# Graph attention with residual and layer norm: outputs scaled and added on VectorE, another order on ScalarE, masks made between the halves of a row

**Trace summary.** One profiled execution on the slowest core, in us unless ns is written; L12 is line 12 of the kernel. 1 busy time (PEld: TensorE's weight loads), 2 busy tenths in 40 slices (PEclk: granted clock), 3 DMA queues, 4 the chain that ended last, 5 costly groups with the idle time before them and its releaser, 6 DMA issues.

```text
span 3074.7 us, 76698 instructions
## 1 busy us (share of the span) xinstructions
PE 2756.5 (90%) x19430; PEld 2106.0 (68%) x19430; DVE 2199.5 (72%) x6108; ACT 2519.0 (82%) x4198; POOL 1588.3 (52%) x1074
## 2 busy tenths in 40 slices
PE   7975878787878899999999899999998989999997
PEld 4433656565666677777777677777776767766776
DVE  4434656565667678888888688888887777777775
ACT  3544767676777789999999799999998899998897
POOL 0004666665666545555555355555554455555554
PEclk8987989898989999999999899999999999999999
DMA  5898989898989998888888988888889878777775
GB/s 161 285 357 217 229 214 216 220 231 204 233 219 236 227 216 183 182 180 181 181 181 193 228 184 183 181 181 181 184 181 235 184 158 174 153 159 157 173 153 105
DMA packets 1242316, 607.26 MB, mean 198 GB/s; under 512 B 1106336, under 2 KB 1172896, under 8 KB 1236384
## 3 DMA queue, kind: packets, MB, share of 16 engines
q1 hardware_dynamic: 1226272, 535.49, 78.6%
q0 software_dynamic: 16000, 71.31, 7.0%
HBM read 237.50 MB, written 96.47 MB: 109 GB/s over the span
## 4 chain that ended last, share of the span: by engine, by line
PE 53%; SPq 10%; issue 9%; DMA 7%; POOL 6%; ACT 4%; DVE 2%; POOLq 0%; DVEq 0%; ACTq 0%
PE ps_s L855 11%; PE ps_s L860 11%; PE ps_oy L909 9%; PE ps_t L876 9%; SPq L660 8%; PE ps_oy L885 5%; PE ps_oy L894 5%; PE ps_oy L918 3%; DMA stage<-in_adj_dram 3%; POOL part L755 2%; ACT part L969 1%; DMA total<-y_scr 1%; ACT row_f L954 1%; DMA out_dram<-total 1%; POOL total L782 1%
## 5 line engine op out<-in xcount | busy, mean ns | idle before, releaser
L755 POOL TENSOR_TENSOR part<-row_f,part 128x1024 f16<-128x1024 f32 x512 | 1091.4, 2141 | 597.9 <-ACT part L969 596.6
L855 PE MATMUL ps_s<-k_sb,q_sb 128*128 128x512 f32 x2048 | 1013.0, 495 | 244.5 <-DVE ext L1056 194.6
L1056 DVE CUSTOM_DVE_ANT_0 row_f<-ps_s,mask 128x512 f32<-128x512 f32 x1024 | 697.2, 685 | 332.5 <-POOL part L755 189.3
L1076 DVE TENSOR_TENSOR low_w<-ps_t,high_w 128x512 bf16<-128x512 f32 x1024 | 705.3, 689 | 182.2 <-ACT high_w L977 171.6
L1056 DVE CUSTOM_DVE_ANT_0 row_t<-ps_s,mask 128x512 f32<-128x512 f32 x1024 | 691.6, 687 | 184.6 <-PE ps_s L860 165.4
L860 PE MATMUL ps_s<-kx_sb,qx_sb 128*128 128x256 bf16 x4096 | 817.4, 282 | 0.0
L909 PE MATMUL ps_oy<-turned,vf_sb 128*128 128x256 f16 x4096 | 789.3, 275 | 16.2 <-DMA turned<-part 16.1
L977 ACT CAST high_w<-ps_t 128x512 fp32r<-128x512 f32 x1024 | 593.1, 579 | 185.5 <-PE ps_t L876 184.7
L954 ACT ACTIVATE row_f<-row_f,nmax 128x1024 f32<-128x1024 f32 x512 | 589.4, 1151 | 181.7 <-DVE nmax L1068 181.5
L876 PE MATMUL ps_t<-ident,row_t 128*128 128x128 f32 x4096 | 625.3, 276 | 0.0
L855 PEld LDWEIGHTS ps_s<-k_sb,q_sb 128*128 128x128 f32 x2048 | 395.5, 193 | 320.6 <-DVE ext L1056 245.2
(11 more groups left out here) (78 smaller groups left out, 1604.0 us busy)
## 6 DMA issues: line engine op xcount, KB each, us to landing
mask<-mask_scr SPq DMA_DIRECT2D x192, 512.0 KB, 4.3
stage<-in_adj_dram SPq DMA_DIRECT2D x128, 512.0 KB, 5.4
mask_scr<-mask POOLq DMA_DIRECT2D x32, 1024.0 KB, 4.7
turned<-part SPq DMA_TRANSPOSE x1024, 3.3
y_scr<-total POOLq DMA_DIRECT2D x48, 256.0 KB, 4.7
total<-y_scr POOLq DMA_DIRECT2D x48, 256.0 KB, 4.1
q_scr<-high SPq DMA_DIRECT2D x32, 256.0 KB, 2.3
q_sb<-q_scr SPq DMA_DIRECT2D x128, 64.0 KB, 4.3
```

What stands on the lines that cost most here:

```text
L755: nc.gpsimd.tensor_tensor(part[1][u % 2][:, cols], row_f[u % 2][:, cols], part[0][u % 2][:, cols], ALU.subtract).then_inc(second_done, 1)
L855: nc.tensor.matmul(ps_s[s % S_RING][:], q_sb[h][:, b * P:(b + 1) * P], k_sb[:, c * S_W:(c + 1) * S_W], start=True, stop=False)
L1056: nc.vector.tensor_tensor_reduce(row[:, at * S_W:(at + 1) * S_W], ps_s[m % S_RING][:], mask[b][:, c * S_W:(c + 1) * S_W], 1.0, 3e38, ALU.a ...
L1076: nc.vector.tensor_tensor(low[t % RING][:], ps_t[t % T_RING][:], high[t % RING][:].bitcast(F32), ALU.subtract).then_inc(low_done, 1)
```

**Starting point.**

| | before |
|---|---|
| time, median of 3 runs | 3074.38 us (3068.57 to 3074.98) |
| the profiled execution: its time / its span | 3076.28 / 3074.7 us |
| TensorE (PE) busy, matmuls | 2756.5 us, 90% |
| ScalarE (ACT) busy | 2519.0 us, 82% |
| VectorE (DVE) busy | 2199.5 us, 72% |
| GpSimd (POOL) busy | 1588.3 us, 52% |
| mean DMA rate | 198 GB/s |
| granted TensorE clock, mean | 0.959 |

**Computes.**

```python
adj = jnp.maximum(adj, jnp.eye(n))
keys = jnp.einsum('nj,hjk->hnk', x, Wks)
queries = jnp.einsum('nj,hjk->hnk', x, Wqs)
values = jnp.einsum('nj,hjk->hnk', x, Wvs)
atts = jnp.einsum('hqk,hmk->hqm', queries, keys) / 64 ** 0.5
atts = jax.nn.softmax(atts - 1e16 * (1.0 - adj)[None], axis=-1)
out = _layernorm(x + jnp.einsum('hqm,hmk,hko->qo', atts, values, Wo), axis=-1)   # eps 1e-5
```

**Change tried.**

`scale_y` on ScalarE and `add_y` on GpSimd become one operation on VectorE, which reads PSUM, scales and adds into `total`. The exponentials of a `row_t` become one instruction in place of two, and TensorE waits for the whole row. In a step ScalarE now does the copy of sums (`copy_o`) and the high part ahead of the exponentials; `LOW_LAG` grows by one. In the first pair GpSimd makes a mask piece after each half of second parts, and SyncE issues the loads of `adj` for the second block earlier between the transposes. Normalised rows go to a buffer of their own (`result`), and `normalise` comes ahead of the second parts of row 0.

```diff
-    LOW_LAG = TURN_LAG + 2
+    LOW_LAG = TURN_LAG + 3
...
-        sums = sb("sums", [P, ROWS, 4])
+        sums = sb("sums", [P, ROWS, 3])
-        y_sb = [sb(f"y_sb{h}", [P, QB, O]) for h in range(2)]
+        result = sb("result", [P, QB, O])
...
                 def second_row_loads(n):
-                    if n == 3:
-                        next_adj(1, 0)
+                    if n in (0, 2, 3):
+                        next_adj(1, (0, 0, 1, 2)[n])
                 def third_row_loads(n):
-                    if n > 0:
-                        next_adj(1, n)
+                    if n == 0:
+                        next_adj(1, 3)
...
-            def load_total(m, g, before):
-                if due(m):
+            def load_total(m, g, before, normed_before=False):
+                if normed_before:
+                    pool.wait_ge(normed, m - NORMED)
+                    pool.sem_inc(sh.pool_held, 1)
+                elif due(m):
                     pool.wait_ge(stored, 16 * m)
...
-            def add_y(m, h):
-                if h == 0:
-                    pool.wait_ge(total_in, 16 * m + 16)
-                pool.wait_ge(y_scaled[h], QB * m + QB)
-                if h == 1:
-                    pool.wait_ge(summed, 2 * m + 1)
-                nc.gpsimd.tensor_tensor(total[:], total[:], y_sb[h][:], ALU.add).then_inc(summed, 1)
...
             def normalise(m, g):
+                pool.wait_ge(stored, 16 * m)
-                    last = nc.gpsimd.tensor_scalar(total[:, b, :], total[:, b, :], mean_var[:, b, 0:1],
+                    last = nc.gpsimd.tensor_scalar(result[:, b, :], total[:, b, :], mean_var[:, b, 0:1],
-                pool.dma_start(tiles(out)[g], total[:]).then_inc(stored, 16)
+                pool.dma_start(tiles(out)[g], result[:]).then_inc(stored, 16)
...
+            def parts_and_masks(i):
+                def make(b, k):
+                    make_part(nc, pool, sh, i + 1, b, k)
+                make(0, 0)
+                second_part(i, 1, 0)
+                make(0, 1)
+                second_part(i, 1, 1)
+                make(0, 2)
+                make(0, 3)
+                finish_mask(nc, pool, sh, scr["mask"], i + 1, i + 1, 0)
+                second_part(i, 2, 0)
+                make(1, 0)
+                second_part(i, 2, 1)
+                for k in (1, 2, 3):
+                    make(1, k)
+                finish_mask(nc, pool, sh, scr["mask"], i + 1, i + 1, 1)
             def round_(i, g, before=None, keep=True, norming=False, masks=False, scoring=True, first=False):
                 if not first:
                     second_parts(i - 1, 3)
-                    if not norming:
-                        load_total(i - 1, g, before)
+                    if norming:
+                        normalise(i - 2, g - 1)
+                    load_total(i - 1, g, before, normed_before=norming)
                 if scoring:
                     second_parts(i, 0)
-                if norming:
-                    normalise(i - 2, g - 1)
-                    load_total(i - 1, g, before)
-                if not first:
-                    add_y(i - 1, 0)
                 if masks:
-                    make_parts(i, 0, (0,))
-                if scoring:
+                    parts_and_masks(i)
+                elif scoring:
                     second_parts(i, 1)
-                if masks:
-                    make_parts(i, 0, (1, 2, 3))
-                    finish_mask(nc, pool, sh, scr["mask"], i + 1, i + 1, 0)
-                if scoring:
                     second_parts(i, 2)
-                if masks:
-                    make_parts(i, 1, (0, 1, 2, 3))
-                    finish_mask(nc, pool, sh, scr["mask"], i + 1, i + 1, 1)
-                if not first:
-                    add_y(i - 1, 1)
-                    if keep:
-                        store_total(i - 1, g)
+                if not first and keep:
+                    store_total(i - 1, g)
...
             def turn(r, t):
-                if j % (TILES // 2) == 0:
-                    pe.wait_ge(t_done, 2 * (ROWS * r) + (2 * (QB * h + 1) + j // (TILES // 2) + 1))
+                if j == 0:
+                    pe.wait_ge(t_done, ROWS * r + QB * (h + 1))
...
-            def exp_t(r, u, k):
-                tile = row_t[u][:, k * PIECE:(k + 1) * PIECE]
-                nc.scalar.activation(tile, tile, ACT.Exp, bias=nmax[:, u:u + 1], scale=-1.0,
-                                     accum_out=sums[:, u, k + 2:k + 3]).then_inc(t_done, 1)
+            def exp_t(r, u):
+                nc.scalar.activation(row_t[u][:], row_t[u][:], ACT.Exp, bias=nmax[:, u:u + 1], scale=-1.0,
+                                     accum_out=sums[:, u, 2:3]).then_inc(t_done, 1)
...
-            def scale_y(r, h):
-                act.wait_ge(inv_done, 2 * r + (h + 1))
-                if due(r):
-                    act.wait_ge(summed, 2 * r + (h - 1))
-                act.wait_ge(y_made, 2 * r + (h + 1))
-                for b in range(QB):
-                    nc.scalar.activation(y_sb[h][:, b, :], ps_oy[h][:, b, :], ACT.Copy,
-                                         scale=rinv[:, QB * h + b:QB * h + b + 1]).then_inc(y_scaled[h], 1)
...
             def steps(i, n, norming=False):        # ScalarE
                 for s in range(n):
+                    r, t = behind(i, s, OUT_LAG)
+                    if r is not None and t % HEAD == 0:
+                        copy_o(r, t // HEAD)
+                    r, t = behind(i, s, HIGH_LAG)
+                    if r is not None and t % 2 == 0:
+                        high_part(r, t // 2)
                     r, t = behind(i, s, S_ROW)
...
                         if at == 4:
-                            exp_t(r, u, 0)
-                        if at == 6:
-                            exp_t(r, u, 1)
-                    r, t = behind(i, s, HIGH_LAG)
-                    if r is not None and t % 2 == 0:
-                        high_part(r, t // 2)
-                    r, t = behind(i, s, OUT_LAG)
-                    if r is not None and t % HEAD == 0:
-                        copy_o(r, t // HEAD)
-                    r, t = behind(i, s, OUT_LAG + 3)
-                    if r is not None and t % HEAD == 0:
-                        scale_y(r, t // HEAD)
-                    if s == 8 and norming:
+                            exp_t(r, u)
+                    if s == 5 and norming:
                         deviation(i - 2)
...
+            def add_y(r, h):                       # VectorE
+                if h == 0:
+                    dve.wait_ge(total_in, 16 * r + 16)
+                else:
+                    dve.wait_ge(summed, 2 * r + 1)
+                dve.wait_ge(inv_done, 2 * r + (h + 1))
+                dve.wait_ge(y_made, 2 * r + (h + 1))
+                for b in range(QB):
+                    last = nc.vector.scalar_tensor_tensor(out=total[:, b, :], in0=ps_oy[h][:, b, :],
+                                                          scalar=rinv[:, QB * h + b:QB * h + b + 1], in1=total[:, b, :],
+                                                          op0=ALU.mult, op1=ALU.add)
+                last.then_inc(summed, 1)
...
+                    r, t = behind(i, s, OUT_LAG + 3)
+                    if r is not None and t % HEAD == 0:
+                        add_y(r, t // HEAD)
-                    for at, work in ((6, row_stats), (7, moments), (9, inverse_std)):
+                    for at, work in ((0, row_stats), (1, moments), (7, inverse_std)):
```

More of the change, by code:

```diff
@@ L118, in finish_mask @@
     diag = sh.mask[b][:, bass.ds(g * QB * P + b * P, P)]
-    done = DIAG * (QB * n + b)
     pool.wait_ge(sh.part_made, PARTS * (QB * n + b + 1))
     pool.sem_inc(sh.pool_held, 1)
+    done = DIAG * (QB * n + b)
     nc.gpsimd.tensor_tensor(sh.over[:], diag, sh.ident[:], ALU.mult).then_inc(sh.diag_done, 1)
@@ L595, in attention @@
         inv_done = sem("inv_done")
-        y_scaled = [sem(f"y_scaled{h}") for h in range(2)]
         total_in = sem("total_in")
@@ L747, in tiles, with second_part @@
                 return t.rearrange("(g b p) o -> g p b o", b=QB, p=P)
+            def second_part(r, u, k):
+                pool.wait_ge(first_done, 2 * (ROWS * r) + (2 * u + k + 1))
+                pool.sem_inc(sh.pool_held, 1)
+                cols = slice(k * PIECE, (k + 1) * PIECE)
+                nc.gpsimd.tensor_tensor(part[1][u % 2][:, cols], row_f[u % 2][:, cols], part[0][u % 2][:, cols],
+                                        ALU.subtract).then_inc(second_done, 1)
             def second_parts(r, u):
                 for k in range(2):
-                    pool.wait_ge(first_done, 2 * (ROWS * r) + (2 * u + k + 1))
+                    second_part(r, u, k)
+            def load_total(m, g, before, normed_before=False):
+                if normed_before:
+                    pool.wait_ge(normed, m - NORMED)
                     pool.sem_inc(sh.pool_held, 1)
-                    cols = slice(k * PIECE, (k + 1) * PIECE)
```

(21 more changed lines are left out.)

**Forecast.** It took GpSimd's waits, then DMA, to bound the first pair, TensorE pairs two and three, and GpSimd's waits to slow the last. Gains of 80, 10 and 40 us sum to 130: 2945 us, range 2885 to 3025.

**Effect.** The kernel now needs 3.3% less time.

| | before | after |
|---|---|---|
| time, median | 3074.68 us (3068.57 to 3080.76, 4 runs) | 2972.75 us (2966.87 to 2978.07, 4 runs) |
| ratio, 95% interval | | 0.967 (0.964 to 0.970) |
| the profiled execution: its time / its span | 3076.28 / 3074.7 us | 2976.14 / 2974.5 us |
| busy PE / ACT | 2756.5 / 2519.0 us | 2755.2 / 2291.1 us |
| busy DVE / POOL | 2199.5 / 1588.3 us | 2228.8 / 1428.9 us |

What follows compares the result with a forecast made beforehand.

Steps and rivals of the forecast that it cites:

- three causes: First pair: loads issued earlier, output additions off GpSimd and second parts between mask pieces should end GpSimd's waits of about 8 and nearly 4 us.
- the next limit: First pair: once GpSimd's waits go, DMA bounds the round, busy 0.94 of 50.2 us, so 47 us.
- I take 44.5 us: First pair: the round length assumed after the change, below DMA's 47 us because part of that is queueing.
- forecast at 80 us: First pair: 5.7 us saved in each of some 14 rounds, 80 us in all.
- the additions taken off GpSimd and the new order there: First pair: with the early loads, these should remove GpSimd's waits and fit its 32.8 busy us in a shorter round.
- forecast 10 us: Pairs two and three: the total gain counted from ScalarE's relief, VectorE's added work and TensorE's idle time.
- 0.8 us of TensorE's idle time a round: Pairs two and three: idle time to win from, with ScalarE losing some 3 us and VectorE gaining about 1.5.
- the way to the slower side: VectorE's additions delay the score buffers 1.5 us in all 64 rounds, DMA keeps the first pair at 50 us: about 3130 us.
- forecast 40.5 us a round: Last pair: rounds fall from 43.2 to about 40.5 us, giving 40 us over 15 rounds.
- the two waits at the buffer: Last pair: GpSimd no longer waits for the store before loading the total, nor for the load before adding; 40 us.
- DMA holding the first pair at 47 us: First pair: DMA keeps the round at 47 us while the other gains come; the time is near 2980 us.

**Why the prediction was right in sum, and where its terms were off.**

The forecast was 2945 us in 2885 to 3025; measured were 2972.75 us, 102 us less than before where 130 were forecast. The main causes: loads of `adj` issued earlier on SyncE took some 54 us out of the first pair of heads (alone, in the kernel before, they made the time 54 us shorter), and in the last pair 48 us went, in three steps: 20 with ScalarE's new order and the new place of the normalisation together, 10 with the additions on VectorE, and 18 with a buffer of its own for the normalised rows.

**First pair: right mechanism, size off, and two of its three causes idle.** The prediction said that VectorE's stall (up to 14.7 us a round) came from GpSimd waiting for adjacency data, that the early loads would end it, and that DMA would be the next limit. The first and the third hold; the second holds in part, as the stall shrank from 145.8 to 49.3 us and the wait for adjacency data from 102.4 to 63.2 us (300 to 950 us), and neither went. With those loads moved and nothing else the kernel took 3020 us, 54 less than before, and the first pair was as short as with the whole change. The step that failed is the size: "I take 44.5 us", since part of the 47 us of DMA busy time was taken for queueing. It was not: a round takes 47.4 us on average, at a DMA share of 1.02, so its DMA time (share times length) is 48 us and no less than before. With 2.0 MB less written a round, in stores that nothing in the round was seen to wait for, it took 42.2 us, so throughput is the limit. That term was forecast at 80 us and gave 54. The prediction also credited the additions taken off GpSimd and the new order there. With GpSimd's old order of masks and second parts put back the time was 2970 us, and with the old additions put back the first pair kept its length: neither adds anything once the loads are early and DMA is full. With the loads late again and the rest of the change kept, the kernel took 2997 us, only 24 more than with them early, so without the early loads other parts of the change would give about 30 us of the same gain; which of them was not separated.

**Pairs two and three: forecast 10 us, measured none, as two effects cancel.** The prediction saw 0.8 us of TensorE's idle time a round and let ScalarE's relief, set against VectorE's added work, win part of it. The step that failed is that it took VectorE's cost for smaller than ScalarE's gain; the two are alike. The relief is real and gives all of it: with the additions put back on ScalarE and GpSimd and the rest of the change kept, a round took 38.3 us instead of 39.1. The additions on VectorE cost it again: 39.0 us, since a mask behind them is late twice a round and TensorE waits 0.37 us each time for a score buffer. This is the way to the slower side that the prediction named, at half of the 1.5 us it feared, and it costs 0.7 us a round, 22 us over the 32 rounds.

**Last pair: forecast 40.5 us a round, measured 40.4; the gain was 48 us, not 40,** because a round before took 43.8 us, and the prediction, which counted 292 matmuls to a round where the trace has 296, made it 43.2. Its reason, that GpSimd waits in a row for a store, a load and an addition, holds in parts. Over 14 rounds: 613 us before; 593 with the old additions and rows normalised in place, but with the new place of the normalisation and ScalarE's new order; 583 with the additions and the statistics' new steps on VectorE as well; 566 with the separate buffer. The prediction put all on the two waits at the buffer; 20 of the 48 us come from what it hadn't counted there. What of the 20 is ScalarE's order and what the place of the normalisation was not separated. Additions on VectorE without the buffer took 3002 us in all, more than the 2981 with the old additions and no buffer: they pay the 22 us of pairs two and three, their last pair is only 10 shorter, as VectorE waits for the late total (10 us in all) and TensorE for VectorE, and the end is 8 us longer. The buffer with the old additions was not tried, as there is no room for it beside the two scaled outputs: moving the additions is what made the room.

The prediction also gave the time for DMA holding the first pair at 47 us with the rest coming as forecast: near 2980. DMA did hold it there, but the rest did not come as forecast: the first pair gave 54 us where 3.2 us a round make 45, pairs two and three gave none of 10, and the last pair 48 in place of 40. That the total lies within 8 us of 2980 is in part luck, since these misses cancel.

**What to carry to other kernels.**

Here a DMA busy share of 0.94 over a stalling round of 50.2 us was a floor of 47 us (share times length) and not slack: with the stall's cause removed a round took 47.4 us, and less only when bytes went. It is one kernel's evidence for trying that length first as the next round's. Taking the additions off GpSimd gave the first pair nothing, as GpSimd was waiting anyway; in the queue of VectorE, which frees TensorE's score buffers, they cost 0.7 us a round of pairs two and three although VectorE was idle 15% of the time. When several parts of a change aim at one stall, try each alone on the old kernel: here the earlier loads alone did the whole of it in the first pair.

**What the runs showed of the hardware that was not expected.**

- VectorE's scale and add of 128x256 f32 from PSUM took 474 ns, hardly less than ScalarE's scaled copy of the same tile before (493 ns), while its subtraction of 128x512 took 686 ns: half the columns cost 69% of the time.
- One exponential over 2048 columns took 2004 ns where two over 1024 took 1154 ns each, and one read of the accumulator (about 190 ns) went with it: about 0.5 us less for each of the four rows of a round.
- Cutting 18% of a DMA-bound round's bytes (2.0 of 11.3 MB) shortened it by 11%: the stores were cheaper by the byte than the rest, in which 16 transposes are. In the kernel after, GpSimd's queue, stores for the most part, moved 2.62 MB in 15.5% of the engines' time, and SyncE's 8.83 MB in 86.1%.
- TensorE's granted clock in the first pair went with its idle time: 0.90 before, where it stalled up to 13.9 us, 0.93 after, and 0.99 with small stores, where it was busy 94%. In one stall before, in which TensorE had nothing to do from 602 to 610.8 us, it read 1.00 up to 605 us, 0.50 from 606 to 615 us and 1.00 again at 616 us: the two levels, 2.4 and 1.2 GHz, of which a mean between is a mix.
